# A four-layer network on one core: nine stages ahead of a state-space scan become two streamed ones, a weighted sum gets two buffers, and one attention pass loads both pairs of heads ahead

### Which function is being tuned?

```python
xz = h @ in_proj_w                      # 128 -> 512
x, z = jnp.split(xz, 2, axis=-1)        # 256 channels each
y = causal_conv(x, conv_w, 4 taps) + conv_b
x = silu(y)
proj = x @ x_proj_w                     # 256 -> 64 + 16 + 16
dt = softplus(_rms(dt_raw, dt_ln_w) @ dt_proj_w + dt_proj_b)
Bm = _rms(B_raw, b_ln_w)
Cm = _rms(C_raw, c_ln_w)
```

### What was edited?

The nine stages become two. `project_and_convolve` (called `inconv` in names) takes one chunk of 512 tokens at a time: four matmuls into a ring of eight banks, ScalarE copies the two that go to the convolution and applies Silu to the other two, VectorE convolves 512 tokens with the two halves of the channels taken in turn, and ScalarE applies the last Silu one chunk later. `scan_inputs` (called `si`) does all the rest for chunks of 512 tokens; each engine goes through a table of steps in which a step stands one, two or three chunks behind the first one. `weighted_sum` gets two buffers of everything, and its float32 matmul stands first. In the hyperbolic pass the loop over pairs is written out, queries and keys of both pairs have tiles of their own and a semaphore of their own, and SP issues both pairs' loads ahead of the first pair's stores; the second pair's minima go to the same tile `mr` as the first's, after a wait for `m_done`.

The diff, cut to its core:

```diff
-def conv_silu(nc, xpre, xs, w, bias):
...
+def project_and_convolve(nc, hm, in_proj, xpre, xs, zs, w, bias):
+    pad, RING = K_CONV - 1, 8
...
+            def _(pe):
+                for c in range(NC):
+                    for j in range(4):
+                        n = 4 * c + j
+                        if n >= RING:
+                            pe.wait_ge(copied, n - RING + 1)
+                        pe.matmul(ps[:, n % RING, :], in_proj[:, j * 128:(j + 1) * 128], cols(hm, c), start=True, stop=True).then_inc(made, 1)
...
+                for c in range(NC):
+                    for j in range(4):
+                        n = 4 * c + j
+                        act.wait_ge(made, n + 1)
+                        if j < 2:
+                            act.activation(xpre[:, j, place(c, pad)], ps[:, n % RING, :], ACT.Copy).then_inc(copied, 1)
+                        else:
+                            act.activation(cols(zs[:, j - 2, :], c), ps[:, n % RING, :], ACT.Silu).then_inc(copied, 1)
+                    if c:
+                        gate(c - 1)
+                gate(NC - 1)
...
+                for c in range(NC):
+                    dve.wait_ge(copied, 4 * c + 2)
+                    for k in range(K_CONV):
+                        for h in range(2):
...
+def scan_inputs(nc, xs, dt, bc, W, C):
...
+                def project(c):
+                    if c >= 2:
+                        pe.wait_ge(normed, 2 * (c - 1))
...
+                def variance(c):
+                    pe.wait_ge(squared, 2 * c + 2)
+                    if c:
+                        pe.wait_ge(ln_done, 2 * c)
...
+                def steps_of(c):
+                    pe.wait_ge(normed, 2 * c + 1)
+                    if c:
+                        pe.wait_ge(p_taken, 2 * c)
...
+                for k in range(NC + 2):
+                    slot(k, ((project, 0), (variance, 1), (steps_of, 2)))
...
+                for k in range(NC + 2):
+                    slot(k, ((squares, 0), (roots, 1), (soft, 2)))
...
+                for k in range(NC + 3):
+                    slot(k, ((finish, 3), (scale, 1), (split, 1), (positive, 2)))
...
     n = len(consts) + 1
-        w_ps, o_ps = sc.ps("w_ps", [128, n, CH]), sc.ps("o_ps", [128, CH])
-        o_sb = sc.sb("o_sb", [128, CH])
+        w_ps, o_ps = sc.ps("w_ps", [128, 2, n, CH]), sc.ps("o_ps", [128, 2, CH])
+        o_sb = sc.sb("o_sb", [128, 2, CH])
...
-                with pe.Fori(0, NC) as c:
-                    wait(pe, done, c + 1)
+                for c in range(NC):
+                    if c >= 2:
+                        pe.wait_ge(done, c - 1)
+                    pe.matmul(o_ps[:, c % 2, :], lhsT, cols(src, c), start=True, stop=True).then_inc(out_ready, 1)
...
-        q, k = sc.sb("q", [64 + rows, 2, S], BF16), sc.sb("k", [64 + rows, 2, S], BF16)
+        q, k = (sc.sb(n, [64 + rows, pairs, 2, S], BF16) for n in ("q", "k"))
...
-                with sp.Fori(0, pairs) as hp:
-
-                    sp.wait_ge(summed, (hp + 1) * nh)
+                for hp in range(pairs):
                     n_dma[0] = 0
                     for j in range(4):
...
+                    n_dma[0] += ch["load"](sp, hp, loaded[hp])
+                for hp in range(pairs):
+                    sp.wait_ge(o_copied, hp * CPB + (CPB + 1))
...
             def load_m(sp, hp, sem):
+                if hp:
+                    sp.wait_ge(m_done, hp * 8)
...
-            linear(nc, "in_proj", [
...
-            conv_silu(nc, xpre, xs, W["conv_w"], W["conv_b"])
...
-            linear(nc, "x_proj_dt", [
...
-            norm(nc, "rms_dt", hm[0:64, :], hm[0:64, :], C["ones64"], C["eps6"], center=False, gain=W["dt_ln"], rows=64)
-            linear(nc, "dt_proj", [
...
-            linear(nc, "x_proj_bc", [
...
-            norm(nc, "rms_bc", hm[0:96, :], hm[0:96, :], C["bcmean"], C["eps6"], center=False, gain=W["bc_ln"], rows=96)
-            split3(nc, "split_bc", hm[0:96, :], bc, 96, 32)
-            softplus(nc, dt, hm)
+            project_and_convolve(nc, hm, W["in_proj"], xpre, xs, zs, W["conv_w"], W["conv_b"])
+        scan_inputs(nc, xs, dt, bc, W, C)
```

More of the change, by code:

```diff
@@ L363, in _ @@
                 steps = Steps(dve, own)
[L364 to L399, removed]
@@ L402, in softplus, with scale @@
[L402 to L426, removed]
+                def scale(c):
+                    dve.wait_ge(rstd_ready, 2 * c + 2)
+                    if c >= 2:
+                        dve.wait_ge(dt_ready, c - 1)
+                    for i, (out, ps, gain) in enumerate(((hm, a_ps, W["dt_ln"]), (bn, b_ps, W["bc_ln"]))):
+                        dve.scalar_tensor_tensor(out=out[0:row[i], c % 2, :], in0=ps[0:row[i], c % 2, :], scalar=gain,
+                                                 in1=rstd[0:row[i], i, c % 2, :], op0=ALU.mult, op1=ALU.mult).then_inc(normed, 1)
@@ L965, in _ @@
             @block.vector
             def _(dve):
-                dve.sem_inc(done, 1)
                 steps = Steps(dve, own)
-                with steps.loop(NC, n) as c:
-                    wait(dve, spread, c + 1)
+                for c in range(NC):
+                    dve.wait_ge(spread, c + 1)
                     for k, (_, b) in enumerate(consts):
-                        steps(dve.scalar_tensor_tensor(out=cols(x, c), in0=w_ps[:, k, :], scalar=b, in1=cols(x, c),
+                        steps(dve.scalar_tensor_tensor(out=cols(x, c), in0=w_ps[:, c % 2, k, :], scalar=b, in1=cols(x, c),
@@ L1334, in _ @@
                 pool.wait_ge(pool_step, 1)
-                with pool.Fori(0, pairs) as hp:
-                    wait(pool, summed, (hp + 1) * nh, alone)
+                for hp in range(pairs):
+                    pool.wait_ge(summed, (hp + 1) * nh)
                     for b in range(B):
-                        src = values[:, b * ST:(b + 1) * ST, bass.ds(hp * 2 * HD + head0 * HD, 2 * HD)]
+                        first = hp * 2 * HD + head0 * HD
+                        src = values[:, b * ST:(b + 1) * ST, first:first + 2 * HD]
                         pool.tensor_copy(vq[:, :, 2 * b:2 * b + 2, 0:HD], src.rearrange("p t (v d) -> p t v d", v=2)).then_inc(v_ready, 1)
@@ L1370, in weigh @@
                     mm.then_inc(summed, 1)
-                with pe.Fori(0, pairs) as hp:
-                    pe.wait_ge(loaded, (hp + 1) * (16 * n_dma[0]))
+                for hp in range(pairs):
+                    pe.wait_ge(loaded[hp], 16 * n_dma[0])
                     pe.wait_ge(v_ready, hp * 2 + 2)
```

148 lines of the change are left out of this document (115 added, 33 removed).

### Where does the old version spend its time?

How to read it: one execution, slowest core, us unless ns; L and a number is a source line. 1 busy time by engine, 2 the same in 40 slices (tenths; PEclk the granted TensorE clock), 3 DMA queues, 4 the chain that set the end, 5 groups by cost and what they waited for, 6 DMA issues and landing times. The chain is left out here.

```text
span 6919.2 us, 84441 instructions
## 1 busy us (share of the span) xinstructions
PE 5147.8 (74%) x23563; PEld 1831.3 (26%) x23563; DVE 5178.2 (75%) x6483; ACT 4138.5 (60%) x5955; POOL 1827.9 (26%) x1241
## 2 busy tenths in 40 slices
PE   4499987879548778332333688888867999999999
PEld 2133332333212222000000122222214444444443
DVE  5399996343667664697896699999974888888887
ACT  3466664424445446798896699999971333333333
POOL 0077773000010000000000000000001777777776
PEclk7699998879779889555555799999996999999999
DMA  0000000000032130000001233332331101111110
GB/s 18 26 1 0 0 0 18 15 0 0 17 107 40 21 64 14 15 0 14 0 0 37 58 44 39 44 40 40 45 37 34 27 20 31 31 25 23 31 31 13
DMA packets 205415, 176.97 MB, mean 26 GB/s; under 512 B 145523, under 2 KB 186751, under 8 KB 196831
## 3 DMA queue, kind: packets, MB, share of 16 engines
q1 hardware_dynamic: 205038, 172.33, 13.0%
HBM read 121.05 MB, written 51.23 MB: 25 GB/s over the span
## 5 line engine op out<-in xcount | busy, mean ns | idle before, releaser
L2076 DVE TENSOR_REDUCE cs_neg<-cs_s_ps 128x1 f32<-128x1024 f32 x1024 | 1185.0, 1215 | 67.1 <-PE cs_s_ps L1940 49.1
L1994 ACT ACTIVATE cs_E<-cs_s_ps,cs_neg 128x1024 f32<-128x1024 f32 x1024 | 1136.6, 1115 | 69.1 <-DVE cs_neg L2076 61.5
L2349 ACT ACTIVATE da_P<-da_P 128x1024 f32<-128x1024 f32 x512 | 541.2, 1057 | 931.4 <-DVE da_P L2424 912.4
L2390 POOL TENSOR_TENSOR da_psum<-da_psum,da_P 128x1024 f32<-128x1024 f32 x384 | 904.9, 2356 | 367.2 <-ACT da_P L2349 334.3
L2407 DVE TENSOR_REDUCE da_mx<-da_s_ps 128x1 f32<-128x1024 f32 x512 | 623.8, 1220 | 199.3 <-PE da_s_ps L2273 199.2
L1368 PE MATMUL hypb_o_ps<-hypb_P,hypb_vq 128*32 128x512 f32 (+3 forms) x640 | 193.6, 932 | 608.6 <-DVEq L1758 404.6
L2424 DVE TENSOR_TENSOR da_P<-da_s_ps,da_lift 128x1024 f32<-128x1024 f32 x512 | 600.6, 1215 | 3.5 <-PE da_s_ps L2277 3.4
L1940 PE MATMUL cs_s_ps<-cs_q,cs_k 64*128 64x512 bf16 x2048 | 401.9, 396 | 261.4 <-ACT cs_E L1994 220.5
L2273 PE MATMUL da_s_ps<-da_k,da_q 64*128 64x512 f32 x2048 | 552.3, 617 | 22.3 <-DMA da_v<-vf 16.2
L1951 PE MATMUL cs_r_ps<-cs_E,cs_w 128*32 128x512 f32 x4096 | 550.8, 612 | 2.5 <-POOL cs_w L2036 0.9
L568 POOL TENSOR_TENSOR scan_hC<-scan_h,scan_c_sb 128x512 f32<-128x512 f32 x256 | 400.2, 1583 | 559.7 <-DVE scan_h L605 558.3
(11 more groups left out here) (448 smaller groups left out, 9294.1 us busy)
## 6 DMA issues: line engine op xcount, KB each, us to landing
da_q<-qf SPq DMA_DIRECT2D x32, 512.0 KB, 8.8
da_k<-kf SPq DMA_DIRECT2D x32, 512.0 KB, 10.5
cs_q<-q_parts SPq DMA_DIRECT2D x384, 32.0 KB
cs_k<-k_parts SPq DMA_DIRECT2D x384, 32.0 KB
qf<-cs_side_sb SPq DMA_DIRECT2D x32, 256.0 KB, 3.5
kf<-cs_side_sb SPq DMA_DIRECT2D x32, 256.0 KB, 5.3
vf<-cs_side_sb SPq DMA_DIRECT2D x32, 256.0 KB, 5.7
da_v<-vf SPq DMA_DIRECT2D x16, 512.0 KB, 11.6
```

Source lines behind the costliest of these rows:

```text
L1994: act.activation(E[:, seg.slot(t, E_RING), h, :], s_ps[:, seg.slot(u, RING, 2), :], ACT.Exp, bias=neg[:, g, j, h:h + 1], accum_out=z[:, g, ...
L2076: dve.tensor_reduce(neg[:, g, j, h:h + 1], s_ps[:, seg.slot(u, RING, 2), :], AX.X, ALU.max, negate=True).then_inc(maxed, 1)
L2349: act.activation(P[:, g % RING, :, :], P[:, g % RING, :, :], ACT.Exp).then_inc(exped, 1)
L2390: pool.tensor_tensor(psum[:, :, :], psum[:, :, :], P[:, g % RING, :, :], ALU.add).then_inc(pooled, 1)
```

### How fast was the old version?

| | us |
|---|---|
| median of 3 runs (lowest, highest) | 6929.41 (6923.68, 6935.76) |
| the profiled execution | 6921.02 |
| its span | 6919.2 |
| TensorE, VectorE, ScalarE, GpSimd busy | 5147.8, 5178.2, 4138.5, 1827.9 |

### What was predicted before the run?

Ahead of the scan, 218 us were taken as pure sequence, one engine working at a time, with waits also in the weighted sum and hyperbolic pass. Savings of 25 + 40 + 19 + 20 = 104 us from 6929.4 gave 6825 us, range 6799 to 6863.

### Did it help?

Faster: a run takes 1.3% less time than it did.

The changed kernel takes 6845.43 us at the median of 4 runs (6838.46 to 6845.75), the kernel before beside it 6932.59 (6923.68 to 6941.67): 0.9872 of it, 95% interval 0.9855 to 0.9889, 87 us less where 104 were forecast. The profiled execution took 6845.2 against 6921.0, 76 less.

The account below looks back on a forecast made before the run.

Parts of the forecast that it names:

- Part A: in_proj and convolution: VectorE sets the pace, 5.0 us a chunk; 25 us saved, bounds 13 to 28.
- Part B: scan_inputs: 106 us instead of 145.7, slots of 11.7 us; 40 us saved, bounds 15 to 58.
- the ring: In scan_inputs, variance, roots, scale and project two chunks later wait for each other in turn; 9.5 or 14.8 us a slot.
- a mix of clocks: In scan_inputs, TensorE spends some time at either clock level in each slot, giving 11.7 us a slot.
- its 9.5 and 14.8: Slot times in us in scan_inputs at TensorE's high clock and at its low clock.
- Rivals 1 and 2: scan_inputs at 1.2 GHz, total saving 79 us, 6850 (chance 0.22); or at 2.4 GHz, 122 us, 6807 (chance 0.18).
- rival 1: scan_inputs held at 1.2 GHz takes 131 us and saves 15; whole kernel 6850 us; chance 0.22.
- Part C: Weighted sum: with two buffers VectorE sets the pace, 2.95 us a chunk; 19 us saved, bounds 17 to 21.
- its lowest bound of 17: Weighted sum at the low clock throughout, TensorE and VectorE both at 3.0 us and waiting for each other; 17 us saved.
- Part D: Hyperbolic pass: second pair's loads done early, GpSimd's copy late next; 20 us saved, bounds 17 to 30.
- the sum: Whole kernel: savings 25 + 40 + 19 + 20 = 104 us, giving 6825 us.
- what would show it: Signs; last: wrong if the two new stages together take under 132 or over 192 us, or the scan's time changes.

Follow-up runs that it names:

- slot_order: Changed kernel with, in scan_inputs' slots, variance ahead of project on TensorE and roots ahead of squares on ScalarE; 6812.44 us, ratio 0.9831.
- the second execution: The changed kernel run again with nothing altered, beside the kernel before; 6832.79 us against 6930.30, ratio 0.9860.
- gen_hyp_only: The kernel before with only the new weighted sum and hyperbolic pass; 6889.9 us, ratio 0.9954.

### Why was the prediction right, and where it was not?

**The total** lies in the range, 20 us above the forecast in the first comparison; in the second the ratio of 0.9860 against the forecast's 0.9850 leaves 7. The four parts together are 106 us in the traces for 104, and that closeness is partly luck: A and B gave 5.5 more than forecast, C and D 3.8 less. The 30 us that were lost elsewhere stood in no term; that the range still held them is luck too.

**Part A** was forecast at 47 us and 25 saved: 45 and 27. VectorE set the pace, with 4.9 us a chunk for 5.0; busy 39.38 of 45.0 us, 88% where I had asked for over 90, since the first 5 us are the fill. The granted clock was 0.84 and not near 1; it cost nothing, since VectorE never waited. The convolution's chunks took 39.1 us, not my 40.3. The estimate from the Trainium skill's slope for VectorE ("Vector Engine (DVE) Microarchitecture Reference", section 5.2), 38.9 us, is nearer.

**Part B** was forecast at 106 us and 40 saved, with the ring as bound and a mix of clocks: 102 and 43, slots of 10.8 us on average (170.31 to 224.37, five slots) for 11.7, at a clock of 0.80. (The middle of its 9.5 and 14.8 is 12.2 and not 11.7; with that the forecast would have been 109.) The ring is shown by `slot_order`, and so is what the prediction missed: it described the ring, but didn't ask why `project` of two chunks later had to stand in it. 20 us lay there. Rivals 1 and 2 fell together: the low clock came at the start of slots only. Of the six `project` from 170.31 on, four began at 1.2 GHz and two at 2.4, after waits of 1.9 to 3.8 us; a slot that began low took 11.1 to 12.4 us, one that began high 9.7. The section of the Trainium skill that spoke for rival 1 ("TensorE: Matmul & The Clock Gate", "HAM oscillation — how this bites in real kernels") had the direction right: the clock does fall again after waits. But here it fell only after some of them, and cost 1.4 to 2.7 us a slot, not the whole stage.

**Part C** saved 16.7 for 19, a little under its lowest bound of 17. Its step is 3.39 us, not 2.95: the clock was 0.50 throughout and TensorE set the pace. The bound had this case, but priced TensorE's chunk at 3.0 (1.71 for the float32 matmul, 1.29 for the three small ones). It was 3.39 (2.00 and 1.39), as a chunk's matmuls had been in the kernel before, where the earlier trace rows give 27.66 us for eight, 3.46 each. The float32 matmul before and after, x2 for its two records:

```profile
1770.02 2.08 PE L957 MATMUL gen_o_ps<-l1f_h,l_wt 128*128 x2
```

```profile
1704.08 2.08 PE L1060 MATMUL gen_o_ps<-l1f_h,l_wt 128*128 128x512 f32 x2
```

**Part D** saved 18.5 for 20. The boundary gave the 20, GpSimd's copy was what was late next, and the 1.5 are the later start of the first pair, which it had put at 0 to 2.

**The step that failed** is the unwritten one behind "the sum": that code which isn't changed takes the time it took. The last sentence of "what would show it" named this as a failure, and it happened: the scan took 6 us more. It was the price of 80 instructions put ahead of a loop. Of the other losses the cosine pass's 7.1 was chance; of the column softmax's 14.7, 6 went in the second execution and 9 stayed, which the place of ScalarE's loops may explain; the dot pass is open: 339.9 us in the kernel before and in `gen_hyp_only`, 342 to 350 in all eleven other profiles, whatever their places.

### What carries over to other kernels?

When code is put in or taken out ahead of a long loop, count its instructions on each engine and look, afterwards, for idle time without a releaser at the turns of that loop (its price is how much longer the whole turn became, not the idle time itself), for short instructions that suddenly take 2 us, and for packets of the instruction queues at these moments; a few dozen idle instructions under an existing wait can tell whether the place is to blame, and may win it back. When steps of several chunks are put into one slot, draw the ring of waits and ask of every step on it whether it has to stand there: here two lines in another order were worth 20 us, more than the weighted sum's second buffer (16.7). One execution can't tell a loss of 6 us in an untouched stage from the clock rising later, even if six kernels agree: run the same kernel twice.

### What did the runs show of the hardware that was not expected?

- A stage whose VectorE loops have 328 instructions took 785 to 786 us, 787 to 788 or 791 to 792 by their place alone, with 14 to 15 fetches of 8 KB in the first case and 34 to 35 in the others.
- An idle time of 2.4 us at a turn cost 0.5, since the two multiplications behind it then took 1.29 us and not the 3.24 that they take beside GpSimd's; one of 4.5 us cost 2.7.
- What looks like such a stall can hide inside an instruction's record: 128 x 4 elements in 2.34 us instead of 0.18, with a fetch in each of the six.
- The same stage of the same kernel got 2.4 GHz after 10 us in one execution and after 30 in another, with TensorE over 90% busy meanwhile in the slower case (granted clock 0.50, busy 9.36 to 9.86 of each 10 us).
- 176 semaphore increments on VectorE took about 20 us: they filled the wait of 12.16 us at the start and 8.2 more.
